# A decoder layer on eight cores: transfers around the first rows reordered, the last query unit and the third additions moved between engines

## What was changed

SyncE stacks keys and queries of the first half block by block, sends two of the second half's key blocks ahead of the first rows and two behind, and the second query block and the next layer's key weights after these. The start loads the second key block ahead of the first rotary table. The last query unit is rotated and split on GpSimd, all but its swap, in a buffer in SBUF. The value products of the first two tiles take the low weight parts last. GpSimd adds the third tile of all heads in the second group, VectorE that of all heads in the third. Weight splits for k1 move behind the second group. The last tile's layer norm of the later two layers leaves out two scalars, one low half goes to GpSimd, and the last output products are reordered.

```diff
 def pool_heads(g):
-    return (NC, NC - 1, 2, 0)[g]
+    return (NC, NC, 0, 0)[g]
...
         def rotor(i):
-            return (O_ACC, S_ACC)[i % 2]
+            return prob[:, 2, 0] if i == UNITS - 1 else (O_ACC, S_ACC)[i % 2][:, :]
...
             for t in range(KT):
-                if t:
-                    load_block("k", t)
                 load_block("q", t)
+                if t == 0:
+                    load_block("k", 1)
                 sp.dma_start(tables[t], d["rotary"][t]).then_inc(table_in[t], 16)
+                if 0 < t < KT - 1:
+                    load_block("k", t + 1)
...
-            stack_first_keys(SELF, 0, range(2))
-            stack_queries(SELF, 0, range(2))
-            stack_first_keys(SELF, 0, (2,))
-            stack_queries(SELF, 0, (2,))
-            sp.wait_ge(cos_done, UNITS // 2)
-            sp.wait_ge(sin_done, UNITS // 2)
-            sp.dma_start(acc[:, :, :], d["a_wo"]).then_inc(o_raw_in, 16)
-            stack_first_keys(SELF, 0, range(FIRST, NC))
-            stack_queries(SELF, 0, range(FIRST, NC))
-            stack_first_keys(SELF, 1, range(1))
+            for a in range(NC):
+                stack_first_keys(SELF, 0, (a,))
+                stack_queries(SELF, 0, (a,))
+                if a == 1:
+                    sp.wait_ge(cos_done, UNITS // 2)
+                    sp.wait_ge(sin_done, UNITS // 2)
+                    sp.dma_start(acc[:, :, :], d["a_wo"]).then_inc(o_raw_in, 16)
+            stack_first_keys(SELF, 1, range(2))
+            max_rows(SELF, 0)
+            stack_first_keys(SELF, 1, range(2, NC))
             stack_queries(SELF, 1, range(1))
             load_next_keys(0)
-            max_rows(SELF, 0)
             load_next_keys(1)
-            stack_first_keys(SELF, 1, range(1, NC))
             stack_queries(SELF, 1, range(1, 2))
...
                     for c in range(pool_heads(g)):
+                        if g == 1 and c == pool_heads(g) - 1:
+                            scale_out(layer, 0)
...
-                    if g == 1:
-                        scale_out(layer, 0)
...
+            block_low("k", 1)
             times_cos(0)
-            block_low("k", 1)
+            block_low("q", 1)
             times_cos(1)
-            block_low("q", 1)
...
+            turned, last = rotor(UNITS - 1), UNITS - 1
+            pool.wait_ge(swapped, UNITS)
+            pool.tensor_tensor(turned, turned, tables[KT - 1][:, 1], ALU.mult).then_inc(last_sin, 1)
+            pool.wait_ge(last_sin, 1)
+            pool.wait_ge(cos_done, UNITS)
+            pool.tensor_tensor(turned, turned, work_of(SELF, last)[1], ALU.add).then_inc(last_turned, 1)
+            pool.wait_ge(part_hi_done, UNITS)
+            pool.tensor_tensor(parts_of(SELF, last)[1], turned, parts_of(SELF, last)[0], ALU.subtract).then_inc(last_split, 1)
...
             def between_self(g):
-                if g < 2:
-                    split_low("k1", 2 * g, 2 * g + 2)
+                if g == 1:
+                    split_low("k1")
...
             def between_cross(g):
-                if g < 2:
-                    for t in (2 * g, 2 * g + 1):
+                if g in (1, 2):
+                    for t in (2 * g - 2, 2 * g - 1):
...
+                    base, short = small_count(layer, t), layer > SELF and t == QT - 1
+                    if not short:
+                        pool.tensor_tensor(ln[:, t, 1:2], mv[:, t, 0:1], minus_one[:, :], ALU.mult).then_inc(ln_small, 1)
+                    pool.wait_ge(ln_small, base + 1)
                     pool.tensor_tensor(ln[:, t, 2:3], ln[:, t, 0:1], neg_half[:, :], ALU.pow).then_inc(ln_small, 1)
+                    if short:
+                        continue
...
                         i = GI["score", layer, n, c]
+                        if layer == SELF and n == 1 and c == 0:
+                            act.wait_ge(last_split, 1)
...
             def between_self(n):
-                if n < KT:
-                    split_tile("k1", n)
+                if KT <= n < 2 * KT:
+                    split_tile("k1", n - KT)
...
-            for i in range(UNITS):
+            for i in range(UNITS - 1):
                 swap(i)
                 if i >= 1:
                     low_unit(i - 1)
                 times_sin(i)
                 rotated(i)
+            swap(UNITS - 1)
             reduce(SELF, 0, 0)
-            low_unit(UNITS - 1)
+            low_unit(UNITS - 2)
             reduce(SELF, 0, 1)
...
+            def value_order(layer, m):
+                if layer == CROSS or m >= 6 * KT:
+                    t, n = divmod(m, 3 * KT)
+                    k, part = divmod(n, 3)
+                    return t, n, k, part
+                if m < 4 * KT:
+                    t, n = divmod(m, 2 * KT)
+                    k, part = divmod(n, 2)
+                    return t, n, k, 2 * part
+                t, k = divmod(m - 4 * KT, KT)
+                return t, 2 * KT + k, k, 1
...
-            out_products(CROSS, 0, (NGRP - 1,))
-            for t in range(1, QT):
-                out_products(CROSS, t, (NGRP - 2, NGRP - 1))
+            for g, tiles in ((NGRP - 1, (0, 1)), (NGRP - 2, (2, 3)), (NGRP - 1, (2, 3))):
+                for t in tiles:
+                    out_products(CROSS, t, (g,))
```

More of the change, by code:

```diff
@@ L85, in used_count, with small_count @@
     return layer * (STEPS - 2) + n + 1 - (n >= KT * ALL_ADDED + KT - 1)
+def small_count(layer, t):
+    return 4 * (QT * layer + t) - 2 * max(layer - 1, 0)
 def ln_count(layer, t):
@@ L220, in decoder @@
         part_hi_done, unit_split, unit_split_pool = sem("part_hi_done"), sem("unit_split"), sem("unit_split_pool")
+        last_sin, last_turned, last_split = sem("last_sin"), sem("last_turned"), sem("last_split")
         k_in, k_rest_in = [sem(f"k_in{a}") for a in range(NC)], [sem(f"k_rest_in{a}") for a in range(NC)]
@@ L315, in stack_keys @@
             def stack_keys(layer, blocks):
-                sp.wait_ge(unit_split, UNITS + KT if layer else UNITS - 1)
+                sp.wait_ge(unit_split, UNITS - 1 + KT if layer else UNITS - 1)
                 hi, lo = parts(layer, "k")
@@ L325, in stack_first_keys @@
             def stack_first_keys(layer, half, blocks=range(FIRST)):
-                sp.wait_ge(unit_split, UNITS + 2 * half + 2 if layer else KT * half + 3)
+                sp.wait_ge(unit_split, UNITS - 1 + 2 * half + 2 if layer else KT * half + 3)
                 hi, lo = parts(layer, "k")
@@ L339, in stack_queries @@
                 elif layer == CROSS:
-                    sp.wait_ge(unit_split, UNITS + CROSS_DVE)
+                    sp.wait_ge(unit_split, UNITS - 1 + CROSS_DVE)
+                elif half:
+                    sp.wait_ge(last_split, 1)
                 else:
-                    sp.wait_ge(unit_split, KT * half + KT)
+                    sp.wait_ge(unit_split, KT)
                 hi, lo = parts(layer, "q")
@@ L353, in stack_first_queries @@
                 for j in range(2):
-                    sp.wait_ge(unit_split, UNITS + KT + j + 1)
+                    sp.wait_ge(unit_split, UNITS - 1 + KT + j + 1)
                     for r, part in enumerate((hi, hi, lo)):
@@ L529, in attention @@
                                            ALU.add).then_inc(acc_added, 1)
-                        if g == ALL_ADDED and c > 1 or g == 1:
+                        if g == ALL_ADDED and c > 1:
                             pool.wait_ge(acc_added, acc_count(q, 1, c))
@@ L541, in attention @@
                                            ALU.add).then_inc(acc_added, 1)
-                        if g == ALL_ADDED or g == 1:
+                        if g == ALL_ADDED:
                             pool.wait_ge(acc_added, acc_count(q, 2, c))
-                    if g == 1:
-                        scale_out(layer, 0)
                     between(g)
@@ L559, in ln_scalars @@
                     pool.tensor_tensor(ln[:, t, 0:1], mv[:, t, 1:2], eps[:, :], ALU.add).then_inc(ln_small, 1)
-                    pool.tensor_tensor(ln[:, t, 1:2], mv[:, t, 0:1], minus_one[:, :], ALU.mult).then_inc(ln_small, 1)
-                    pool.wait_ge(ln_small, 4 * n + 1)
+                    base, short = small_count(layer, t), layer > SELF and t == QT - 1
+                    if not short:
+                        pool.tensor_tensor(ln[:, t, 1:2], mv[:, t, 0:1], minus_one[:, :], ALU.mult).then_inc(ln_small, 1)
+                    pool.wait_ge(ln_small, base + 1)
                     pool.tensor_tensor(ln[:, t, 2:3], ln[:, t, 0:1], neg_half[:, :], ALU.pow).then_inc(ln_small, 1)
-                    pool.wait_ge(ln_small, 4 * n + 3)
+                    if short:
+                        continue
+                    pool.wait_ge(ln_small, base + 3)
                     pool.tensor_tensor(ln[:, t, 3:4], ln[:, t, 1:2], ln[:, t, 2:3], ALU.mult).then_inc(ln_small, 1)
+            block_low("k", 1)
             times_cos(0)
-            block_low("k", 1)
+            block_low("q", 1)
             times_cos(1)
```

(81 more changed lines are left out.)

## The program it belongs to

```python
def attn(x, Wq, bq, Wk, bk, Wv, bv, W0, b0):          # self attention
    q, k, v = rope(x @ Wq + bq), rope(x @ Wk + bk), x @ Wv + bv   # rope over the whole width
    a = softmax(heads(q) @ heads(k).T / sqrt(32))
    return merge(a @ heads(v)) @ W0 + b0
def xattn(x, ctx, Wq, Wk, Wv, Wo):                     # no bias, no rope, weights transposed
    a = softmax(heads(x @ Wq.T) @ heads(ctx @ Wk.T).T / sqrt(32))
    return merge(a @ heads(ctx @ Wv.T)) @ Wo.T
def ffn(x, Win, bin_, W1, b1, W2, b2, Wout, bout):     # 64 units, 16 inner values each
    s = x @ Win + bin_
    g = einsum('btmh,mh->btm', relu(s[..., None] * W1 + b1), W2) + b2
    return g @ Wout + bout
x = layernorm(x + attn(x)); x = layernorm(x + xattn(x, ctx)); x = layernorm(x + ffn(x))
```

## Baseline

| | before |
|---|---|
| time, median of 3 runs (us) | 259.0 (258.71 to 259.15) |
| the profiled execution: its own time, span (us) | 260.03, 258.2 |
| spans of the 8 cores (us) | 253.1 to 258.2 |
| TensorE busy (us) | 241.3 (93%) |
| VectorE busy (us) | 184.3 (71%) |
| GpSimd busy (us) | 145.2 (56%) |
| ScalarE busy (us) | 144.9 (56%) |
| chain that ended last | PE 66%, DVE 12%, POOL 7%, issue 5%, DMA 3%, ACT 3% |

### One profiled run, no edit

The page is one execution under the profiler, slowest core; times in us unless marked ns, Lnnn a source line. Parts: engine busy times, 40 slices in busy tenths (PEclk is TensorE's granted clock), DMA queues, the critical chain, the costliest instruction groups (busy, mean ns, idle before and its releaser), DMA issues.

```text
span 258.2 us, 3619 instructions; the slowest of 8 cores (253.1 to 258.2 us)
## 1 busy us (share of the span) xinstructions
PE 241.3 (93%) x1200; PEld 149.4 (58%) x1200; DVE 184.3 (71%) x266; ACT 144.9 (56%) x268; POOL 145.2 (56%) x159
## 2 busy tenths in 40 slices
PE   7989979994999999999999999999999998999991
PEld 7868758642444444444887788754444443558850
DVE  2479899962568889865696148878588799367853
ACT  3556644283556668653587235198577675725623
POOL 2099872536809988460078018109999884507254
PEclk9999999998699999999999999999999999999999
DMA  6997899693410040019518459783000000000004
GB/s 143 297 334 250 190 208 272 173 218 91 94 32 1 4 162 3 3 16 354 203 81 195 110 118 206 189 189 97 3 2 3 1 5 0 0 3 3 0 0 162
DMA packets 12266, 28.50 MB, mean 110 GB/s; under 512 B 4437, under 2 KB 4695, under 8 KB 11480
## 3 DMA queue, kind: packets, MB, share of 16 engines
q1 hardware_dynamic: 12248, 28.28, 40.9%
HBM read 14.44 MB, written 1.05 MB: 60 GB/s over the span
## 4 chain that ended last, share of the span: by engine, by line
PE 66%; DVE 12%; POOL 7%; issue 5%; DMA 3%; ACT 3%; SPq 2%; DVEq 0%; ACTq 0%; POOLq 0%
PE g L1432 12%; PE x L1310 10%; PE o_acc L1336 10%; PE g L1270 8%; PE g L1290 6%; PE x L1391 6%; PE s_acc L1352 6%; DMA k_stack<-prob 3%; PE x L1276 3%; DVE acc L1011 2%; SPq L332 2%; POOL w_lo L600 2%; PE x L1549 2%; POOL inv_sum L512 1%; PE x L1536 1%
## 5 line engine op out<-in xcount | busy, mean ns | idle before, releaser
L954 DVE TENSOR_REDUCE neg_max<-x 128x2 f32<-128x1024 f32 x64 | 75.7, 1215 | 18.6 <-PE x L1310 18.5
L736 ACT ACTIVATE prob<-g 128x512 f32<-128x512 f32 x112 | 60.9, 596 | 36.1 <-PE g L1432 31.8
L1432 PE MATMUL g<-q_stack,k_stack 98*128 98x512 f32 x128 | 48.7, 450 | 5.3 <-ACT prob L736 4.0
L1432 PEld LDWEIGHTS g<-q_stack,k_stack 98*128 98x128 f32 x128 | 22.4, 193 | 41.6 <-ACT prob L736 25.2
L1310 PE MATMUL x<-k_stack,q_stack 96*128 96x512 f32 x128 | 39.2, 409 | 0.1
L528 POOL TENSOR_TENSOR acc<-res,prob 128x512 f32<-128x512 f32 x16 | 21.6, 1368 | 18.9 <-PE s_acc L1352 11.8
L528 POOL TENSOR_TENSOR acc<-prob 128x512 f32<-128x512 f32 x16 | 21.6, 1373 | 17.2 <-ACT prob L736 11.6
L1336 PE MATMUL o_acc<-prob,values 128*32 128x512 f32 x224 | 30.7, 620 | 0.2
L1310 PEld LDWEIGHTS x<-k_stack,q_stack 96*128 96x128 f32 x128 | 23.9, 193 | 7.1 <-DVE neg_max L954 1.3
L540 POOL TENSOR_TENSOR acc<-acc,prob 128x512 f32<-128x512 f32 x18 | 24.2, 1359 | 3.0 <-ACT prob L736 2.2
L559 POOL TENSOR_TENSOR ln<-bn_mv,eps 128x1 f32<-128x1 f32 x12 | 3.1, 259 | 31.4 <-DVE bn_mv L1045 31.4
(11 more groups left out here) (186 smaller groups left out, 447.5 us busy)
## 6 DMA issues: line engine op xcount, KB each, us to landing
k_stack<-prob SPq DMA_DIRECT2D x42, 128.0 KB, 2.4
q_stack<-o_hi SPq DMA_DIRECT2D x16, 128.0 KB, 2.7
q_stack<-acc SPq DMA_DIRECT2D x14, 128.0 KB, 2.3
prob<-xT SPq DMA_DIRECT2D x4, 256.0 KB, 5.9
prob<-a_wq SPq DMA_DIRECT2D x4, 256.0 KB, 9.3
acc<-rotary SPq DMA_DIRECT2D x2, 512.0 KB, 8.5
res<-rotary SPq DMA_DIRECT2D x2, 512.0 KB, 11.6
raw<-a_wv SPq DMA_DIRECT2D x1, 1024.0 KB, 10.4
```

The source lines that it names most:

```text
L736: act.activation(p_tile(layer, n)[:, c], G[i % NG][:, :], ACT.Exp, scale=SCALE).then_inc(g_evac, 1)
L954: dve.reduce_max(neg_max[:, a % 2, col:col + 2], X[n % NX][:, :].rearrange("p (t k) -> p t k", t=2), AX.X, negate=True).then_inc(x_done, 1)
L1432: pe.matmul(g_bank(("score", layer, n, c))[:, :], k_stack[0:98, slot, P * kt:P * kt + P], q_stack[0:98, slot, :], start=True, stop=True).t ...
```

## A guess before measuring

The prediction took the kernel, where the change acts, to be bound by order, not by one engine's throughput. Its terms: 259.0 - 3.2 - 2 + 1.5 - 0.5 = 254.8 us, range 251.5 to 257.6.

## On the chip

The edit cost 3.5% of the run time.

The changed kernel takes 267.66 us (median of 4 runs, 267.15 to 270.94) against 259.06 us for the kernel before on the same chip: a ratio of 1.0352, 95% interval 1.0301 to 1.0403. Forecast were 254.8 us. Further down, some kernels have cores on which TensorE's granted clock is low for most of the run; their times can't be read without it, so spans of single cores stand beside them.

A forecast was written before the change was run, and what follows sets the result against it.

The forecast's parts named there:

- the third one of the forecast: Middle groups: GpSimd's fourth addition and two more weight splits, partly absorbed by its wait, add 1.2 us in self attention, 0.3 in the second.
- Cross attention: Middle groups of the second attention: weight splits only move there, so plus 0.3 us.
- The first rows: Self attention's third key tile: reordered transfers land the last key by about 57, stall of 4.07 us under 1: minus 3.2 us.
- The lead-in: Start: last unit leaves VectorE, value products need high parts first, second key block split earlier: minus 2 us of perhaps 3.
- The tail: End of the kernel: the short layer norm and the reordered last products give minus 0.5 us.
- The way named for a slower result: Ahead of the third group: loaded GpSimd delays sums, stacked queries hold the next maxima; all gains lost, about 260 us; slower 0.05.

## Looking back

### Why the prediction was wrong

**The main cause.** The kernel became 8.6 us slower (259.06 to 267.66 us) because the changed GpSimd program shuts VectorE out for 8 us in self attention. GpSimd now adds a fourth head's third tile, splits four weight tiles instead of two behind it, and no longer waits on its own results between the additions, so it runs one two-input operation behind the other. VectorE's subtraction for the low half of the first attention output fell into that run and took 8.32 us instead of 0.98; the maxima behind it came late, TensorE stood idle for 5.83 us and then ran at the lower clock level (a granted 0.50, 1.2 GHz). On the slowest cores this cost 8.6 us. The rest nearly cancels: 4.1 us gained ahead of it, 3.2 lost in cross attention and 0.5 gained in the tail make, with the 8.6, the 7.2 us between the two spans. GpSimd's changed second group alone, put into the kernel before, cost 10 us (268.92 against 258.94 us, 1.0371 to 1.0435), with the subtraction at 8.6 us on every core. The other way round, with GpSimd in the changed kernel waiting on its own last result between the splits and the same work, it took 0.94 us, and with one wait ahead of the last split 3.40 us.

The Trainium skill states in "SBUF — State Buffer", section "SBUF: two separate sides", that a VectorE operation with two SBUF inputs and a GpSimd operation that reads SBUF contend for one pair of ports, held for a whole instruction, and that the loser blocks fully. The trace agrees on the blocking and goes further: here the loser was blocked not for one instruction but for four splits and three additions in a row.

**The step that failed** is the third one of the forecast: "plus 1.2 us in self attention and plus 0.3 in the second" for the middle groups, where additions and weight splits change place between VectorE and GpSimd. It counted GpSimd's added work (a fourth addition of 1.34 us, two more splits of 3.43 us) against GpSimd's own idle time. GpSimd's lateness was not the cost: it even stood idle for 8.41 us later. The cost fell on another engine that needs to get in between GpSimd's operations. The step measured 8.6 us in self attention (0.4 came back by its end and was lost again ahead of cross attention) and 3.2 us in cross attention. The 3.43 us were misread besides: each of the two splits of the kernel before took 1.7 us because a VectorE operation held it up; four in a row took 5.01 us in all, 1.25 us each.

**Cross attention** was mis-sized too. Four third additions on VectorE, beside GpSimd's splits moved there, took 5.74 us instead of two in 2.35 us, the sums behind them started 1.2 us later, and TensorE, after waiting 2.04 us for them, ran at the lower clock level, which cost another 1.5 us on this core and on two others; the remaining 0.5 us went a few steps earlier. With the waits between the splits in place, giving two additions back to GpSimd did not mend it (cores at 256.8 to 261.8 us, against 253.4 to 257.3 without that): VectorE then stood behind GpSimd elsewhere. What is due to the moved splits and what to the additions was not told apart.

**The first rows.** The mechanism was right and its worth was not. ScalarE's wait of 4.07 us for the last keys is gone, but 3.2 us were forecast for it, and about 0.5 us were left: the next first rows, now issued behind 1 MB of weights and the remaining stacks, took 5.7 us to land, and TensorE waited 3.31 us for them and lost speed at the lower clock.

**The lead-in** (the last query unit taken off VectorE, the value products with their high parts first, the second key block earlier) gave more than forecast, 3.6 us instead of 2: the first weighted products began at 51.38 instead of 54.98 us. Core by core the lead there is 0.4 to 6.6 us, 3.2 us on the mean, so its size is known roughly. Its reason held an error: the value products had been said to begin only at 37.05 us, but they began at 32.60 us, and 37.05 us is where they went on after waits of 0.28 and 1.04 us for GpSimd's low weight parts. With the first rows that is 4.1 us ahead of the third group, where 5.2 had been forecast.

**The tail** (the short layer norm, the reordered last products) was right: 0.47 us came back there, 0.5 were forecast.

**The way named for a slower result** had the right place (GpSimd loaded ahead of the third group) and the wrong mechanism (delayed sums and stacked queries), with about 260 us; it was given 0.05.

**A second cost, not in the forecast,** shows when the kernel runs again. On the chip of that run it took 273.51 us (1.0497 to 1.0599), because pairs of cores, in some runs all, had a granted clock of 0.81 from about 16 us to 175 us. The changed start, with the second key block loaded ahead of the first rotary table and split earlier, brings it. With the old start, and with one third addition back on VectorE, which frees the subtraction, no core of 10 runs fell, and the kernel took 259.22 us (ratio 0.9992, 0.9963 to 1.0021). That addition is not what keeps the clock: with it back and the changed start, pairs fell in all 5 runs, though on another chip. So where the clock falls, the denser start costs more than it gives. What in the start does it is argued, not shown, as loads and splits went back together: TensorE waited 0.65 us near 15 us on the slowest core of the kernel before, and the change removes that wait. In each of the four profiled executions in which some pairs fell, those pairs had waited least between 8 and 15.5 us (0.00 to 0.54 us for both TensorEs of a pair together, the others of the same execution 0.23 to 2.19 us), while with the old start the pairs waited 1.27 to 3.28 us. But in the profiled execution of the first measurement pairs that waited 0.27 and 0.28 us kept their clock, so a short wait does not always bring the fall.

### What to carry to other kernels

Before giving GpSimd more work off the critical path, look which VectorE operations with two SBUF inputs must get in between: an unbroken run of GpSimd operations can hold such an operation for many of them (seven here), so leave a wait on GpSimd's own last result, or a VectorE operation that holds it up, early in the run. A shorter wait on one transfer is worth only what the next transfer in the same queue leaves of it. And when all cores run TensorE densely, a gain at the start can be paid back in the granted clock: look at the clock of every core, not only at the slowest.

### What the runs showed of the hardware

- VectorE's subtraction of 128x512 took 0.94, 3.40 and 8.32 us with the same work around it, as GpSimd's first wait behind its request stood after one, three or seven operations.
- It also got in without such a wait (0.92 us) when a VectorE addition had held up the first of GpSimd's splits, as in the kernel before. Likewise in cross attention, where a VectorE addition ran first, three more of 1.77 to 1.79 us took turns with three GpSimd operations of 1.59 to 1.75 us. Why the run is open in these cases is not shown.
- In four profiled executions TensorE's granted clock stood at 0.81 from about 16 to 175 us on pairs of cores, with the other cores at up to 1.00; over a whole run this makes a mean under 0.89. Pairs with such a mean were seen, on one chip, in 16 of 17 runs of four kernels with the changed start and in 1 of 7 runs of the kernel before; on the other in all 4 runs of the changed kernel, in none of 14 runs of two kernels with the old start and in none of 20 of the kernel before; and in 1 of the 4 runs in which the changed kernel was first measured.
